# An AdaLN block with attention and a gated mixture of experts: q's three parts stored once and loaded in three blocks, the last unit's attention in two halves of the tokens, and small steps of the opening and of the gate at other places

## The chip, the core and the metric

The kernel is written by hand for one core of a Trainium2 chip, without a scheduler: every engine walks the same list of steps, and semaphores hold them together. The metric is the device time of one execution in microseconds (us). The kernel before was timed in 3 runs: median 715.97 us, 715.92 to 716.66.

## The reference, cut to what matters

```python
mod = (silu(c) @ wmod).reshape(4, 6, 1, 128)        # sa, ca, ga, sb, cb, gb
h = layernorm(x) * (1 + ca) + sa                     # x: 4 batches, 512 tokens, 128 features
q, k, v = heads(h @ Wq + bq), heads(h @ Wk + bk), heads(h @ Wv + bv)      # 16 heads of 8
att = softmax(causal(q @ k.T / sqrt(8))) @ v
x = x + ga * (att @ Wmix + bmix)
h = layernorm(x) * (1 + cb) + sb
logits = h.mean(axis=1) @ gate_w.T + gate_b          # 4 experts, the best 2 of each batch
for each batch, for its two best experts e:          # weight w[b, e] = softmax(logits)[e]
    y = encoder_layer_e(h)    # full attention, 16 heads; ln1; relu FFN 128-512-128; ln2
    moe += w[b, e] * y
x = x + gb * moe
```

## The kernel before, in words

**Units.** The work is cut into 12 units. Units 0 to 3 (kind A) are the causal attention of one batch each, units 4 to 11 (kind B) the encoder layer of one chosen expert on one batch. `NU` is 12, and u counts bodies from -2 to 12.

**Bodies, ticks and slots.** Each body has 16 ticks of 4 slots. In body u, TensorE (PE) computes for unit u the transposed scores of 4 heads a tick ("T", `key_scores`, 128 keys by 512 queries, fewer in kind A) and the product with v ("P", `attention_product`, one tick later), ScalarE (ACT) the exponentials between them (L836). Ahead of that, PE computes scores by queries ("S", `score_tile`, L1002) whose row maxima VectorE (DVE) takes (L1285 masked, kind A; L1288, kind B); ticks 8 to 15 of body u do this for groups 0 and 1 of unit u+1, ticks 0 to 7 for groups 2 and 3 of unit u. A group g is 4 of the 16 heads. The maxima of a group are split into three bf16 parts by GpSimd (POOL, `split_max`, steps `mx0` to `mx3`), transposed by PE (`off0` to `off3`, L1055), copied by ACT (L855) and sent by a DMA into three rows of the stack of q (`load_off`, L451); T of that group waits for it.

**Parts and stacks.** For accuracy q and k are each split into three bf16 parts (`q`, `k`, `q2`, `k2`: ACT L914 and L918, POOL L735, L737, L741). The scores need each part of q against each part of k, 9 x 8 = 72 contraction rows a head. So q's parts are written to DRAM three times and k's three times (`store_parts`, steps `scrq` and `scrk`, L520; `store_first_parts` for unit 0, in two halves of the features, L533), and read back as stacks of 72 rows by 4 heads (`load_stack`, steps `stk0` to `stk3`, L507), one DMA for q and one for k a group. All these DMAs, and nearly all others, are issued by SyncE (SP) in the order of the steps; a step that waits holds up the ones behind it.

**Other steps of a body.** LayerNorms, projections, transposes (`O0`, `O1`, `aT`, `opA`, `opB`, `x1T`), the FFN (`ff0` to `ff3`, `out0` to `out3`), and for kind A the gate: `gsum`, `gate`, `rank`, `pick`, `sel`. Each step stands in a table as (tick, slot, name); every engine runs its share of it at that place. PE's products for them use the four PSUM banks of `shared` in turn with the score tiles.

**Opening.** Body -1 only fills the pipeline (`OPENING_PLACES`, `OPENING_ITEMS`): unit 0's group 0 is scored straight from f32 (L999), group 1 from the stack, and `warm1`, `warm2` are products whose result nobody reads. In it `store_first_parts(1)`, the second half of unit 0's stores, comes behind `stk1` and `stk0`; unit 1's parts wait for it, on POOL too (`q` waits for `scr_out`).

**End.** Body 12 holds no attention of its own, only the last product of unit 11 and the rest of its layer, one step behind the other. From ln1 on it runs in two halves of the tokens (`last_normalise`, `last_half`); `keep_warm` puts more unread products on PE.

## Time and profile before

| | |
|---|---|
| median of 3 runs | 715.97 us (715.92 to 716.66) |
| the profiled execution, its own time | 715.32 us |
| its span, first to last instruction | 713.5 us |
| PE busy | 670.9 us, 94% of the span |
| DVE busy | 525.2 us, 74% |
| ACT busy | 457.4 us, 64% |
| POOL busy | 307.4 us, 43% |
| mean granted TensorE clock | 0.995 of full |
| DMA | 81788 packets, 78.76 MB; queue of SP and ACT 38.3% of 16 engines |

The profile is of one execution, whose own time is 1.8 us over its span. PE's busy time counts overlapping matmuls once and includes their way through the array, so a busy share near 1 says that PE had always something in it, not that it was at its peak. A line number is one of the listing above.

### The profile page before, as it was taken

Reading aid. Unit: us, or ns where it says so; the run is one execution under the profiler, and the core shown is the slowest. Engines: PE = TensorE matmul, PEld = TensorE weight load, DVE = VectorE, ACT = ScalarE, POOL = GpSimd, SP = SyncE. Lnnn points to the kernel's source line nnn. Section 1 sums busy time; section 2 is a strip of 40 time slices with the busy share of each in tenths; the row PEclk is TensorE's granted clock in tenths of the full one; section 3 lists DMA queues with packets and bytes.
Section 4 is the critical chain, followed back from the end, with each engine's and each line's share of the span. In section 5 each row is a group of like instructions: output and inputs, shape, how many; then the busy total and the mean of one; then the engine's idle time right before and its main releaser. Section 6 shows DMA issues by size and latency. Waiting matters only on the chain.

```text
span 713.5 us, 13034 instructions
## 1 busy us (share of the span) xinstructions
PE 670.9 (94%) x4218; PEld 289.4 (41%) x4218; DVE 525.2 (74%) x1444; ACT 457.4 (64%) x977; POOL 307.4 (43%) x675
## 2 busy tenths in 40 slices
PE   6889999899999999999999999999999999999995
PEld 3434454444543422434434334343443433433344
DVE  5666787868689888868777876886877787688025
ACT  2156757566566677685786677668578666666742
POOL 6444357063170360283273355428327344242444
PEclk9999999999999999999999999999999999999998
DMA  2772542925618218316413721621551352132010
GB/s 75 197 218 66 179 97 69 263 69 159 160 53 236 77 58 251 107 34 184 132 36 91 223 63 41 205 79 35 183 167 35 93 165 67 35 82 58 2 56 16
DMA packets 81788, 78.76 MB, mean 110 GB/s; under 512 B 6580, under 2 KB 78388, under 8 KB 81720
## 3 DMA queue, kind: packets, MB, share of 16 engines
q1 hardware_dynamic: 81618, 77.90, 38.3%
q8 instruction: 34, 0.56, 0.3%
q14 instruction: 34, 0.28, 0.1%
q10 hardware_dynamic: 102, 0.02, 0.0%
HBM read 44.81 MB, written 32.52 MB: 108 GB/s over the span
## 4 chain that ended last, share of the span: by engine, by line
PE 74%; DVE 8%; ACT 6%; DMA 4%; issue 3%; POOL 3%; SPq 2%; POOLq 0%; DVEq 0%; ACTq 0%
PE pv_ps L1046 21%; PE st_ps L1020 17%; PE shared L1002 17%; PE shared L1085 6%; PE shared L1096 4%; ACT probs L836 3%; DVE neg_max L1288 3%; PE shared L1089 3%; DMA qstk<-off_rows 2%; PE shared L1079 1%; PE shared L1073 1%; DMA k_scratch<-k_parts 1%; PE st_ps L1023 1%; ACT att_u L847 1%; DMA x_in<-in_x 1%
## 5 line engine op out<-in xcount | busy, mean ns | idle before, releaser
L836 ACT ACTIVATE probs<-st_ps 128x512 f32<-128x512 f32 (+3 forms) x768 | 372.8, 544 | 151.0 <-PE st_ps L1020 103.6
L1288 DVE TENSOR_REDUCE neg_max<-shared 128x1 f32<-128x512 f32 x512 | 327.0, 683 | 74.3 <-PE shared L1002 70.6
L1020 PE MATMUL st_ps<-qstk,kstk 75*128 75x512 bf16 (+3 forms) x768 | 257.1, 354 | 15.7 <-ACT probs L836 13.0
L1002 PE MATMUL shared<-kstk,qstk 72*128 72x512 bf16 (+3 forms) x752 | 239.4, 356 | 4.4 <-DMA kstk<-k_scratch 1.9
L1046 PE MATMUL pv_ps<-probs,vpad 128*32 128x512 f32 (+3 forms) x1536 | 185.0, 554 | 0.7 <-ACT probs L836 0.7
L1285 DVE CUSTOM_DVE_ANT_0 masked<-shared,mask_q 128x128 bf16<-128x128 f32 (+3 forms) x256 | 113.3, 486 | 39.0 <-PE shared L1002 36.9
L1002 PEld LDWEIGHTS shared<-kstk,qstk 72*128 72x128 bf16 x752 | 71.4, 98 | 164.9 <-DVE neg_max L1288 73.5
L1020 PEld LDWEIGHTS st_ps<-qstk,kstk 75*128 75x128 bf16 x768 | 74.4, 98 | 90.8 <-ACT probs L836 38.0
L668 POOL CAST max_cols<-neg_max 128x16 bf16<-128x16 f32 x48 | 9.4, 196 | 116.2 <-DVE neg_max L1288 74.9
L679 POOL TENSOR_SCALAR var_e<-mv 128x4 f32<-128x4 f32 x22 | 5.0, 227 | 120.6 <-DVE mv L1230 120.2
L1046 PEld LDWEIGHTS pv_ps<-probs,vpad 128*32 128x32 f32 x1536 | 30.2, 108 | 63.8 <-ACT probs L836 35.2
L1023 PE MATMUL st_ps<-mask_k,id_b 128*128 128x128 bf16 x256 | 54.4, 220 | 0.0
L764 POOL TENSOR_TENSOR x_pre<-h_post,rows_post 128x512 f32<-128x512 f32 x8 | 10.2, 1273 | 58.9 <-DMA x_post<-out_x 40.5
L1096 PEld LDWEIGHTS shared<-w_post,hid 128*128 128x128 f32 x256 | 32.7, 192 | 3.9 <-issue 1.7
L1096 PE MATMUL shared<-w_post,hid 128*128 128x128 f32 x256 | 33.8, 277 | 0.0
L1023 PEld LDWEIGHTS st_ps<-mask_k,id_b 128*128 128x128 bf16 x256 | 25.3, 99 | 11.0 <-issue 2.0
L1085 PE MATMUL shared<-x_T,w_post 128*128 128x512 f32 x56 | 28.8, 594 | 0.0
L1399 DVE TENSOR_TENSOR t<-shared,x 128x128 f32<-128x128 f32 x32 | 9.2, 287 | 26.1 <-PE shared L1096 26.1
L948 ACT ACTIVATE hid<-shared,w_post 128x512 f32<-128x512 f32 x28 | 19.3, 691 | 8.9 <-PE shared L1085 8.9
L680 POOL TENSOR_TENSOR rstd<-var_e,minus_half 128x4 f32<-128x4 f32 x22 | 22.8, 1037 | 1.8
L1319 DVE RECIPROCAL recip<-shared 128x32 f32<-128x32 f32 x24 | 8.6, 357 | 19.1 <-PE shared L1079 18.2
L847 ACT ACTIVATE att_u<-pv_ps 128x512 f32<-128x512 f32 x24 | 14.3, 598 | 11.5 <-PE pv_ps L1046 11.5
(183 smaller groups left out, 668.4 us busy)
## 6 DMA issues: line engine op xcount, KB each, us to landing
qstk<-q_scratch SPq DMA_DIRECT2D x48, 288.0 KB
kstk<-k_scratch SPq DMA_DIRECT2D x48, 288.0 KB
q_scratch<-q_parts SPq DMA_DIRECT2D x33, 384.0 KB, 3.4
k_scratch<-k_parts SPq DMA_DIRECT2D x33, 384.0 KB, 4.4
w_post<-in_w_exp SPq DMA_DIRECT2D x8, 579.5 KB, 5.1
rows_post<-in_rows_exp SPq DMA_DIRECT2D x8, 384.0 KB, 3.6
w_in<-in_w_exp SPq DMA_DIRECT2D x8, 193.0 KB, 4.4
q_scratch<-q_parts SPq DMA_DIRECT2D x6, 192.0 KB, 4.3
```

The costliest lines, as they stand in the source:

```text
L680: c.link(pool_tt(rstd0[:, i, :], var_e[:, i, :], minus_half[:, :], ALU.pow))
L836: nc.scalar.activation(probs[:, tick % PBUF, slot, lo:S], st_ps[:, (NJ * tick + slot) % RING, lo:S], ACT.Exp, scale=SCALE).then_inc(exp_do ...
L847: nc.scalar.activation(att_u[:, gp, :], pv_ps[:, :], ACT.Copy).then_inc(ev_done, 1)
L1002: nc.tensor.matmul(dst[:, 0:keys], qstk[0:KROWS, h, t * P:(t + 1) * P], kstk[0:KROWS, h, 0:keys], start=True, stop=True).then_inc(s_full, 1)
L1020: ins = nc.tensor.matmul(st_ps[:, i % RING, lo:S], kstk[0:KALL, h, key * P:(key + 1) * P], qstk[0:KALL, h, lo:S], start=True, stop=(b.step ...
L1023: ins = nc.tensor.matmul(st_ps[:, i % RING, lo:lo + P], id_b[:, :], mask_k[:, :], start=False, stop=True)
L1046: ins = nc.tensor.matmul(pv_ps[32 * j:32 * j + 32, lo:S], vpad[:, key, g, j, :], probs[:, s % PBUF, j, lo:S], start=(key == 0 and g % 2 == 0),
L1085: nc.tensor.matmul(bank(b, name), w, src, start=True, stop=True).then_inc(misc_full, 1)
L1089: return lambda t, dst: nc.tensor.matmul(dst, src[:, t * P:(t + 1) * P], w, start=True, stop=True)
L1096: ins = nc.tensor.matmul(bank(b, name)[:, 0:D], hid[:, c, t * P:(t + 1) * P], w_post[:, i:i + D], start=(c == 0), stop=(c == FC - 1))
L1285: ins = v.tensor_tensor_reduce(masked[:, n % BANKS, 0:keys], scores, mask_q[:, S - keys:S], -1.0, -MASKED, ALU.add, ALU.min, found)
L1288: ins = v.tensor_reduce(found, scores, AX.X, ALU.max, negate=True)
```

## The change

1. **q's parts.** They are written once (`q_dram` is [2, P, PARTS, S]) and read three times; k's copies now stand in three blocks, one a part. The stack's rows are ordered block by block, 24 rows each, so one stack is loaded by six DMAs (three of q, three of k) instead of two; every count of `stk_in` becomes `LOADS["stk"]` = 6 DMAs.
2. **Opening.** The second half of unit 0's stores gets a step of its own, `scr1`, right behind `stk1` and ahead of `stk0` (which goes from (4, 2) to (12, 0)); `v`, `vp0` to `vp2` and `mx0` go earlier, `no1` later; the gate's constants (DVE) go from `vp2` to `off0`; one `warm1` goes from (14, 0) to (13, 0); `k2` and `scrk` of unit 1 go into body 0.
3. **Gate.** The gate of unit 2 goes from ticks 11 to 13 of body 3 to ticks 1 to 5 of body 4.
4. **FFN of unit 10** (body 11): its four evictions go from ACT to DVE.
5. **Last unit.** The eviction of the attention sum, the transposes `aT`, their eviction and `opB` go in halves of the tokens, and `last_normalise` starts on the first half when that is there. Three of the `keep_warm` products of 256 columns are dropped.

```diff
 OPENING_PLACES = {
-    "stk1": (4, 1), "stk0": (4, 2), "ln1s": (8, 3), "ln1a": (9, 1), "nm1": (9, 1), "no1": (9, 3),
...
+    "stk1": (4, 1), "stk0": (12, 0), "ln1s": (8, 3), "ln1a": (9, 1), "nm1": (9, 1), "no1": (11, 3),
+    "mx0": (11, 2), "off0": (11, 3), "stk2": (12, 1), "v-": (11, 3), "v": (11, 3), "vp0": (12, 3), "vp1": (13, 3),
+    "vp2": (14, 3), "hT-": (12, 2), "hT": (12, 2), "q": (13, 2), "k": (14, 2), "q2": (15, 0), "scrq": (15, 1),
 }
...
+OPENING_LATER = {"k2": (0, 0), "scrk": (0, 1)}
+GATE_LATER = {"gsum": (1, 3), "gate": (2, 2), "rank": (3, 2), "pick": (4, 2), "sel": (5, 0)}
...
+def on_act(u, name):
+
+    return name in BY_ACT and not (u == NU - 1 and name[0:2] == "ff")
...
+pass_on(BODIES[1], BODIES[2], OPENING_LATER)
+pass_on(BODIES[5], BODIES[6], GATE_LATER)
...
-        scratch = [2, P, PARTS, PARTS, S]
-        q_dram = nc.dram_tensor("q_scratch", scratch, BF16).ap()
-        k_dram = nc.dram_tensor("k_scratch", scratch, BF16).ap()
+        q_dram = nc.dram_tensor("q_scratch", [2, P, PARTS, S], BF16).ap()
+        k_dram = nc.dram_tensor("k_scratch", [2, PARTS, P, PARTS, S], BF16).ap()
...
-                for dst, src in ((qstk, q_rows), (kstk, k_rows)):
-                    sp.dma_start(dst[0:KROWS, NJ * g:NJ * g + NJ, :], src[v % 2, g // 2, g % 2]).then_inc(stk_in[g], DMA)
+                heads = slice(NJ * g, NJ * g + NJ)
+                for a in range(PARTS):
+                    rows = slice(a * BLOCK, (a + 1) * BLOCK)
+                    sp.dma_start(qstk[rows, heads, :], q_rows[v % 2, g // 2, g % 2]).then_inc(stk_in[g], DMA)
+                    sp.dma_start(kstk[rows, heads, :], k_rows[v % 2, a, g // 2, g % 2]).then_inc(stk_in[g], DMA)
...
+                    if name == "q":
+                        sp.dma_start(dram[v % 2, :, i, :], parts[:, i, :]).then_inc(scr_out, DMA)
...
+                if b.u == NU:
+                    nc.scalar.activation(att_u[:, gp, 0:HALF], pv_ps[:, 0:HALF], ACT.Copy).then_inc(att_low, 1)
+                    nc.scalar.activation(att_u[:, gp, HALF:S], pv_ps[:, HALF:S], ACT.Copy).then_inc(ev_done, 1)
+                    return
...
+                elif not on_act(u, name) and name in ("ff0", "ff1", "ff2", "ff3"):
+                    c = int(name[2])
+                    full(b, name)
+                    i = W_POST - 3 - FC + c
+                    v.tensor_scalar(hid[:, c, :], bank(b, name), w_post[:, i:i + 1], 0.0, ALU.add, ALU.max)\
+                     .then_inc(dve_free, 1)
...
+            def last_rows_half(b, name):
+
+                if name == "aT-":
+                    keep_warm(1, HALF)
+                    evicted(pe, NU, "O0")
+                    for t in range(0, HT):
+                        ins = nc.tensor.transpose(half_aT[:, t * P:(t + 1) * P], attn[:, t, :], id_f[:, :])
+                    ins.then_inc(aT_low, 1)
...
+                elif name == "opB-":
+                    pe.wait_ge(aT_low_free, 1)
+                    pe.wait_ge(wp_in, (NU - NA) * DMA)
+                    for t in range(0, HT):
+                        ins = nc.tensor.matmul(half_op[:, t * P:(t + 1) * P], attn_T[:, t * P:(t + 1) * P], w_post[:, 0:D],
+                                               start=True, stop=True)
+                    ins.then_inc(op_low, 1)
...
-                src = bank_tokens(b, "opB")
-                full(b, "opB")
+                sources = (half_op.rearrange("p (t d) -> p t d", t=HT), bank_tokens(b, "opB")[:, HT:T, :])
```

**Where the order moves, SP in the opening (body -1).** Before: the loads of stack 1 and stack 0, six stores of q and k, the store of mod, then the first load of stack 2.

```order
L507 DMA qstk<-q_scratch 72x4x512 [waits first_out,kones_made]
L507 DMA kstk<-k_scratch 72x4x512
L507 DMA qstk<-q_scratch 72x4x512
L507 DMA kstk<-k_scratch 72x4x512
L533 DMA q_scratch<-q_parts 192x1x512
L533 DMA k_scratch<-k_parts 64x3x512
L533 DMA q_scratch<-q_parts 192x1x512
L533 DMA k_scratch<-k_parts 64x3x512
L533 DMA q_scratch<-q_parts 192x1x512
L533 DMA k_scratch<-k_parts 64x3x512
L555 DMA mod_scratch<-mod 4x768 [waits mod_made]
L507 DMA qstk<-q_scratch 72x4x512 [waits scr_out]
```

The same place of the changed kernel, from the last two of stack 1's six loads on.

```order
L534 DMA qstk<-q_scratch 24x4x512
L535 DMA kstk<-k_scratch 24x4x512
L565 DMA q_scratch<-q_parts 64x512
L567 DMA k_scratch<-k_parts 192x1x512
L565 DMA q_scratch<-q_parts 64x512
L567 DMA k_scratch<-k_parts 192x1x512
L565 DMA q_scratch<-q_parts 64x512
L567 DMA k_scratch<-k_parts 192x1x512
L589 DMA mod_scratch<-mod 4x768 [waits mod_made]
L534 DMA qstk<-q_scratch 24x4x512
L535 DMA kstk<-k_scratch 24x4x512
L534 DMA qstk<-q_scratch 24x4x512
```

The six stores now come right behind stack 1 (six loads of 24 rows), and stack 0's six loads follow them, just ahead of stack 2's.

**POOL, end of body -1, `split_max` of group 1 (`max_cols`) against unit 1's parts.** Before:

```order
L737 TENSOR_TENSOR k_r<-k_f,k_parts 128x512 [waits k_first_part]
L708 COPY vpad<-v_sb 128x4x4x8
L741 TENSOR_TENSOR q_parts<-q_r,q_parts 128x512 [waits q_part_ready]
L708 COPY vpad<-v_sb 128x4x4x8
L741 TENSOR_TENSOR k_parts<-k_r,k_parts 128x512 [waits k_part_ready]
L668 CAST max_cols<-neg_max 128x16 [waits max_done]
L669 TENSOR_TENSOR max_r<-neg_max,max_cols 128x16 [waits parts_chain]
L670 CAST max_cols<-max_r 128x16 [waits parts_chain]
```

And in the changed kernel:

```order
L771 TENSOR_TENSOR k_r<-k_f,k_parts 128x512 [waits k_first_part]
L742 COPY vpad<-v_sb 128x4x4x8
L775 TENSOR_TENSOR q_parts<-q_r,q_parts 128x512 [waits q_part_ready]
L702 CAST max_cols<-neg_max 128x16 [waits max_done]
L703 TENSOR_TENSOR max_r<-neg_max,max_cols 128x16 [waits parts_chain]
L704 CAST max_cols<-max_r 128x16 [waits parts_chain]
L706 TENSOR_TENSOR max_cols<-max_r,max_cols 128x16 [waits parts_chain]
L775 TENSOR_TENSOR k_parts<-k_r,k_parts 128x512 [waits k_part_ready]
```

The last part of k now comes behind the split of the maxima, not ahead of it.

**PE, body 12, from the last product of unit 11 to the first transposes of x1.** Before:

```order
L1046 MATMUL pv_ps<-probs,vpad 32x512 x4
L1103 MATMUL st_ps<-h_T,id_f 128x256
L1079 MATMUL shared<-id_f,att_u 128x128 x8
L1103 MATMUL st_ps<-h_T,id_f 128x256 x2
L1073 MATMUL shared<-id_f,attn 128x128 x4
L1103 MATMUL st_ps<-h_T,id_f 128x256
L1089 MATMUL shared<-w_post,attn_T 128x128 x4
L1103 MATMUL st_ps<-h_T,id_f 128x512 x4
L1108 MATMUL st_ps<-id_f,x_n 128x128 x2
```

And in the changed kernel:

```order
L1095 MATMUL pv_ps<-probs,vpad 32x512 x4
L1152 MATMUL st_ps<-h_T,id_f 128x256
L1128 MATMUL shared<-id_f,att_u 128x128 x8
L1152 MATMUL st_ps<-h_T,id_f 128x256
L1166 MATMUL st_ps<-id_f,attn 128x128 x2
L1172 MATMUL shared<-id_f,attn 128x128 x2
L1178 MATMUL st_ps<-w_post,attn_T 128x128 x2
L1185 MATMUL shared<-w_post,attn_T 128x128 x2
L1152 MATMUL st_ps<-h_T,id_f 128x512 x4
L1157 MATMUL st_ps<-id_f,x_n 128x128 x2
```

`aT` and `opB` are two pieces each, the first of each in a PSUM buffer of the scores, and fewer unread products (L1152) stand between them.

## Rows read from the trace of the kernel before

**Rows 1.** The profile page: parts 3 (DMA queues) and 6 (DMA issues).

```profile
q1 hardware_dynamic: 81618, 77.90, 38.3%
...
q_scratch<-q_parts SPq DMA_DIRECT2D x33, 384.0 KB, 3.4
```

**Rows 2.** Busy time by stretch: PE, PEld, DVE, ACT, POOL, granted clock, DMA share, GB/s.

```profile
26.00:35.00 9.00, 6.63 (x32) 3.45 (x31) 3.59 (x20) 2.33 (x4) 1.00 (x5) 1.00 0.95 261
...
44.20:47.60 3.40, 3.40 (x17) 1.02 (x16) 1.11 (x5) 0.87 (x2) 0.00 (x0) 0.52 1.06 370
...
209.00:225.00 16.00, 14.61 (x112) 6.13 (x110) 15.41 (x40) 8.42 (x26) 2.55 (x8) 1.00 0.56 176
...
300.00:400.00 100.00, 98.53 (x561) 39.28 (x560) 76.47 (x150) 70.19 (x137) 51.70 (x110) 1.00 0.36 105
```

**Rows 3.** The chain that ended last, opening: start us, length us, what.

```profile
21.46 3.00 DMA k_scratch<-k_parts
...
30.20 5.61 DMA k_scratch<-k_parts
```

**Rows 4.** Timeline of SP, opening: start us, length us, and what it is.

```profile
24.54 0.38 SPq L507 DMA_DIRECT2D qstk<-q_scratch  x1
...
27.52 0.62 SPq L533 DMA_DIRECT2D q_scratch<-q_parts  x1
...
35.83 0.31 SPq L507 DMA_DIRECT2D qstk<-q_scratch  x1
```

**Rows 5.** Timeline of the opening, PE and POOL; in brackets the idle time before.

```profile
35.96 0.61 POOL L735 CAST q_parts<-q_f 128x512 bf16<-128x512 f32 x1 [7.57 <-DMA k_scratch<-k_parts]
...
41.06 0.23 PE L1002 MATMUL shared<-kstk,qstk 72*128 72x128 bf16 x1 [1.93 <-DMA kstk<-k_scratch]
...
41.38 1.16 POOL L741 TENSOR_TENSOR k_parts<-k_r,k_parts 128x512 bf16<-128x512 f32 x1
...
43.59 0.23 PE L1055 MATMUL shared<-id_b,max_cols 128*128 128x128 bf16 x1 [1.35 <-POOL max_cols L672]
```

**Rows 6.** Timeline of PE, bodies 2 and 3: T of group 1.

```profile
142.32 0.39 PE L1020 MATMUL st_ps<-qstk,kstk 75*128 75x512 bf16 x1 [0.78 <-DMA qstk<-off_rows]
...
188.00 0.39 PE L1020 MATMUL st_ps<-qstk,kstk 75*128 75x512 bf16 x1 [1.35 <-DMA qstk<-off_rows]
```

**Rows 7.** Timeline of SP and PE, body 2: stack 3, its row DMA, first use.

```profile
134.47 0.75 SPq L507 DMA_DIRECT2D kstk<-k_scratch  x1
...
136.54 0.79 SPq L451 DMA_DIRECT2D qstk<-off_rows  x1
...
143.83 0.28 PE L1002 MATMUL shared<-kstk,qstk 72*128 72x128 bf16 x2
```

**Rows 8.** Timeline of DVE, body 3 (gate) and body 4.

```profile
210.98 0.22 DVE L1341 COPY h_sum_b<-h_sum 128x128 f32<-128x128 f32 x1
...
220.52 0.16 DVE L1384 TENSOR_REDUCE wsel<-pick_w 128x2 f32<-128x8 f32 x1
...
240.86 0.69 DVE L1329 TENSOR_TENSOR t<-shared,mod_post 128x512 f32<-128x512 f32 x1 [1.23 <-PE shared L1089]
```

**Rows 9.** Timeline of PE, body 11, tick 9, behind an FFN eviction on ACT.

```profile
672.36 0.39 PE L1020 MATMUL st_ps<-qstk,kstk 75*128 75x512 bf16 x1 [0.62 <-ACT probs L836]
```

**Rows 10.** Timeline of body 12, ACT, PE and DVE.

```profile
688.37 0.60 ACT L847 ACTIVATE att_u<-pv_ps 128x512 f32<-128x512 f32 x1 [1.19 <-PE pv_ps L1046]
...
691.79 0.69 ACT L929 ACTIVATE attn_T<-shared,w_post 128x512 f32<-128x512 f32 x1 [2.82 <-PE shared L1073]
...
693.52 3.60 PE L1103 MATMUL st_ps<-h_T,id_f 128*128 128x512 f32 x8
693.73 0.42 DVE L1432 TENSOR_TENSOR t<-shared,x_pre 128x256 f32<-128x256 f32 x1 [2.47 <-PE shared L1089]
...
697.78 0.44 PE L1108 MATMUL st_ps<-id_f,x_n 128*128 128x128 f32 x2 [0.66 <-DVE x_n L1450]
...
698.26 0.56 ACT L860 ACTIVATE x_T<-st_ps,w_post 128x256 f32<-128x256 f32 x1 [5.78 <-PE st_ps L1108]
```

More of the change, by code:

```diff
@@ L151, in score, with pass_on @@
         return knd, v, 2 + tick // T if tick < 8 else (tick - 8) // T
+def pass_on(src, dst, places):
+    src.items = [i for i in src.items if i[2] not in places]
+    dst.items += [(*places[name], name, src) for name in places]
 BODIES = [Body(u) for u in range(-2, NU + 1)]
+pass_on(BODIES[1], BODIES[2], OPENING_LATER)
+pass_on(BODIES[5], BODIES[6], GATE_LATER)
+for body in BODIES:
+    body.items.sort(key=lambda i: (i[0], i[1]))
 def walk(slot_step, item):
@@ L512, in store_parts @@
                 for g in range(NQ):
-                    wait(sp, stk_in[g], (v - 1) * 2 * DMA)
+                    wait(sp, stk_in[g], (v - 1) * LOADS["stk"] * DMA)
                 for i in range(PARTS):
@@ L861, in evict_x1T, with evict_aT @@
                                             scale=w_post[:, W_POST - 2:W_POST - 1])
+            def evict_aT(cols, src):
+                return nc.scalar.activation(attn_T[:, cols], src, ACT.Identity, bias=w_post[:, W_POST - 3:W_POST - 2])
             def evict_ff(c, cols, src):
@@ L1109, in turn_x1 @@
                 return ins
+            def last_rows_half(b, name):
+                if name == "aT-":
+                    keep_warm(1, HALF)
[3 more added lines that the diff above has]
+                    ins.then_inc(aT_low, 1)
+                elif name == "aT":
+                    evicted(pe, NU, "O1")
+                    wait_for_bank((NU, "aT"))
+                    for t in range(HT, T):
+                        ins = nc.tensor.transpose(bank(b, "aT")[:, t * P:(t + 1) * P], attn[:, t, :], id_f[:, :])
+                    ins.then_inc(misc_full, 1)
+                elif name == "opB-":
[5 more added lines that the diff above has]
+                    ins.then_inc(op_low, 1)
+                else:
+                    evicted(pe, NU, "aT")
+                    wait_for_bank((NU, "opB"))
+                    for t in range(HT, T):
+                        ins = nc.tensor.matmul(bank(b, "opB")[:, t * P:(t + 1) * P], attn_T[:, t * P:(t + 1) * P],
+                                               w_post[:, 0:D], start=True, stop=True)
+                    ins.then_inc(misc_full, 1)
             def last_half(b, name):
@@ L1169, in item @@
                             keep_warm(1, S // 2)
-                        pe.wait_ge(ev_done, 2 * u)
+                        if u == NU and what == "O0":
+                            pe.wait_ge(att_low, 1)
+                        else:
+                            pe.wait_ge(ev_done, 2 * u)
                     in_bank(b, name, turn_att(int(what[1])))
+                elif u == NU and what in ("aT", "opB"):
+                    last_rows_half(b, name)
                 elif what == "aT":
-                    if first and u == NU:
-                        keep_warm(2, S // 2)
                     evicted(pe, u, "O0" if first else "O1")
@@ L1431, in last_normalise @@
                 for p, tiles in enumerate(halves):
-                    ins = v.tensor_tensor(t2[:, tiles, :], src[:, tiles, :], x_pre[:, tiles, :], ALU.add)
+                    if p == 0:
+                        dve.wait_ge(op_low, 1)
+                    else:
+                        full(b, "opB")
+                    ins = v.tensor_tensor(t2[:, tiles, :], sources[p], x_pre[:, tiles, :], ALU.add)
                     if p == 0:
```

66 lines of the change are left out of this document (41 added, 25 removed), and 3 rows, old and new, of the table OPENING_PLACES.

## The prediction

> **What bounds the kernel now.** I read the busy time by stretch first. In the middle of the run PE has something in it for 98.5 of 100 us at the full granted clock, against 76 us of DVE and 70 of ACT [rows 2]; nothing in the change takes a product off PE there, so units 5 to 10 should stay as they are. What can move is where PE is not that full. There are five such places, read from the chain of waits and the timelines:
>
> - the opening, where PE stands 1.93 us for stack 2 and then 1.35 us for POOL's maxima, and POOL itself stood 7.57 us for the last store of unit 0's parts [rows 5]. That store is on the chain that ended last, for 5.61 us from its issue at 30.20 [rows 3]. Right after these two stands the granted clock is 0.52, so about the 1.2 GHz level, for 3.4 us [rows 2];
> - bodies 2 and 3, where T of group 1 waits 0.78 and 1.35 us for its rows' DMA [rows 6];
> - the end of body 3, where DVE is busy 15.4 of 16 us and PE 14.6 [rows 2];
> - the FFN of body 11, where an eviction on ACT holds up the exponentials and PE stands 0.62 us [rows 9];
> - body 12, where each step waits for the one before [rows 10].
>
> **The change, part by part.** The sum is made against the profiled execution, 715.32 us.
>
> *DMA traffic.* A unit stored 3 x 384 KB of q, now 3 x 128 KB: 768 KB less a unit, at one packet a KB some 9200 of 81618 packets over 12 units [rows 1]. Where the DMA engines are full they move 261 GB/s [rows 2], so 768 KB are 3.0 us of a full queue. Against it stand four more load DMAs a stack, 16 a unit, all on SP. A load's issue took 0.31 to 0.38 us in a free queue [rows 4] and 0.75 in a full one [rows 7]: 1.5 to 3.0 us later for the last piece of each stack, data unchanged.
>
> *Opening.* Before, the last of the second half's stores landed at 30.20 + 5.61 = 35.8, behind two stacks (1152 KB) and its own 1152 KB. Now one stack (576) and 3 x (64 + 192) = 768 KB are ahead: 960 KB less, 3.8 us at 261 GB/s. Issue sets a nearer limit: from 24.54 [rows 4] six loads at 0.4 and five stores at 0.62 bring the last store's issue to 30.0, and a store in a short queue took 3.0 us [rows 3], so 33.0: 2.8 us earlier. SP then issues stack 0 (6 x 0.4) and starts stack 2 near 33.8 instead of 35.83; its six pieces end near 36.2 against 36.6, but with nothing but stack 0 ahead of them and no unit 1 stores beside them. I take its landing 1.4 us earlier than 41.06; ends are 2.0 (the earlier first issue) and -1.5 (four pieces more at 0.38, nothing saved). The second stand then goes as well: the maxima no longer stand behind `k_parts` (1.16 us [rows 5]), the gate's constants sit in an idle stretch of DVE, and POOL may start unit 1's parts when the stores have landed, before 35.96. So 1.4 + 1.2 = **-2.6 us**. What is late next is the exponentials' pace in tick 1.
>
> *Clock.* With one stand of some 2 us instead of two of 3.3 together I expect PE to keep the 2.4 GHz level. Half the clock for 3.4 us cost at most 1.7 us; the stretch is partly bound by ACT and DVE, so I take **-1.2**; ends 0 and -1.7.
>
> *Bodies 1 to 3.* Before, SP's queue at the start of body 2 held q's and k's stores, three more stores and the stack; the row DMA was issued at 136.54 and landed at 142.3, just when T waited for it [rows 6, 7]. Issue now comes 1.5 later by the stack's pieces; the queue is 3.0 us shorter. The two stands, 2.1 us, need 0.8 and 1.35 us: they just go. Ends: half comes back (-1), and -2.8 if a wait of DVE for x_in in body 1 shortens too. I take **-2.1**. Stack 3 has the least room of all stacks: last piece issued 134.47, first used 143.83 [rows 7]; these 9.4 us hold the 3.0 more, as stack 2's landing under load took 5.2 (35.83 to 41.06 [rows 4, 5]).
>
> *Gate.* It is 18 small DVE instructions, 0.22 us for the first and 0.16 for the last [rows 8], with 0.19 as a mean 3.4 us. In body 3 DVE bounds, so up to 3.4 us go there; PE's own 14.6 of 16 us leaves at least 1.4. I take -2.7. In body 4 they fall among scores of kind B, where DVE has stands of 1.23 us for PE [rows 8] but also full ticks, and ACT must wait for the logits in the midst of its exponentials: +1.2. Net **-1.5**, ends 0 and -3.
>
> *FFN of body 11.* Four evictions leave ACT for an idle DVE. Two stands like the 0.62 us [rows 9] go at best; PE's own load (two products of 512 columns a tick) is next: **-0.6**, ends 0 and -1.2.
>
> *Last unit.* Half an eviction costs more than half: 256 columns took 0.56 us, where 512 take 0.60 to 0.69 [rows 10]. O0 starts when half of the sum is out, about 0.2 earlier. Then, for the first half of the tokens: two transposes (0.3 us) as soon as the first half of attn is there (690.3), an eviction of 0.5, two products (0.5), and DVE can add at about 692.0 instead of 693.73. From there to the transposes of x1 4.05 us pass [rows 10]; nothing in them changes. The four warm products (3.60 us) now begin at about 692.4 and end at 696.0, no later than x1 is there. **-1.7**, ends -1.0 and -2.0.
>
> Sum: -2.6 - 1.2 - 2.1 - 1.5 - 0.6 - 1.7 = -9.7, so 705.6 for the profiled execution. The runs' median stands 0.65 us above it (715.97 against 715.32), hence **706.3 us**.
>
> **A rule weighed against it.** The rows show that small transfers overlap: six stores, issued one behind the other, and the last landed 3.0 us after its own issue [rows 3]. The Trainium skill, DMA: Bandwidth & Descriptors, in its section on the anatomy of one DMA, gives each DMA a fixed cost of about 2 us besides its bytes. If the six pieces of a stack paid that one after the other, each stack would come 8 us later: 8 us for each of the two awaited stacks of the opening and some 4 in each of bodies 1 to 4, an estimate of 744 us instead of 706.3. If the cost is only the wait of the last piece, the sum stays. By this trace it overlaps; a milder form of it, from rows alone, is the third rival.
>
> **The rivals.**
>
> 1. *The opening's waits only change places.* SP issues 12 loads and 6 stores where it issued 4 and 6; if stack 2 lands no earlier, PE stands before it for longer, as the work ahead of it got shorter, and the clock falls as before. For it: stack 2's last issue moves only 0.4 us. Against: DMA was 0.95 full in this stretch [rows 2]. Price: 0.8 us left of the opening's 3.8, 709.3. Chance 0.20.
> 2. *The gate and the row DMAs give nothing.* DVE's 3.4 us return whole in body 4, and body 3's row DMA, issued later, is waited for as before. Price +3.6: 709.9. Chance 0.17; with rival 1 together (712.9) another 0.03.
> 3. *Six pieces cost more than the stores save (slower).* Place: SP's queue at the opening and the starts of bodies 1 to 4. It decides when a piece takes over 0.75 us in a full queue, as 4 x 0.75 = 3.0 is what the shorter stores give. At 0.75 each, stacks 1 and 2 of the opening land 3.0 us later and the row DMAs of bodies 1 to 3 some 1.6 later each: +3.0 + 4.8, none of the 5.9 saved (opening, clock, bodies 1 to 3), and gate, FFN and end still give 3.8: 715.97 + 4.0 = 720.0. Chance 0.05.
> 4. *Little is left*: what is gained at one place is lost to a later wait, 715 to 716. Chance 0.04.
>
> **How the numbers follow.** My own case has 0.51; its own range is 703.5 to 708.5. Three runs can tell 0.2%, 1.4 us, from no change. Below 702.8 would take nearly every term at its far end (under 0.1); above 711.5 lie rivals 3 and 4 and most of both together (0.1). So 702.8 to 711.5. Faster by over 0.2% (under 714.5) are my case, rivals 1 and 2 and both: 0.91; within 0.2% 0.04; slower 0.05.
>
> **What would show it.** In the profile after: packets near 72400 on the first queue; a first half of stores landing near 24, the second near 33; PE's stand before the first S from stack 2 ending at about 39.7, no stand for the maxima, the transpose of the maxima near 41.0 instead of 43.59 and no stretch at 0.5 behind it; no wait for off_rows on PE in bodies 2 and 3; DVE at the end of body 3 no longer in the chain; the bodies of units 5 to 9 as long as they were; the first add of body 12 3.6 us behind the start of the attention sum's eviction, where it was 5.36 [rows 10]. The prediction is wrong if a wait for kstk appears in any body past the opening, if the bodies of kind B change length, or if the end shrinks by under a microsecond.

## The result and the profile after

The changed kernel took 712.59 us (median of 8 runs, 710.52 to 723.46; 711.9 without the longest, which the ratio leaves out), the kernel before 715.94 in the same series (8 runs): a ratio of 0.9943, 95% interval 0.9921 to 0.9966. Run again later beside three experiments it gave 712.35 (12 runs) against 716.05, 0.9938 (0.9914 to 0.9963). So it is faster, by 0.6% (0.5% by the medians), and not by the 1.3% that was forecast: 712.6 lies outside the range of 702.8 to 711.5, and so does 711.9. The profiled execution took 711.17 us with a span of 709.2; the repetition's 714.70 with 712.8. In some executions of the kernel before and of several experiments the mean granted clock is 0.982 to 0.988 and the time some 4 us above the others (six of `end_only`'s twelve, five of `gate_only`'s, none of the changed kernel's repetition), so these two medians stand above their traces: without such executions they are 713.4 against 715.6 for the kernel before, and 715.7 against 715.1.

To see where the time goes I read from the trace when the first product P of each body starts; the differences are the bodies' lengths (us). The column of body 11 ends at the last group of P, the next one begins there. Inside a body I count the intervals between the first products of its ticks. The expectations below name these by ticks: tick 3 of bodies 1 to 3 is the third interval; ticks 1, 2, 4, 9 and 11 elsewhere are counted from 0, so the second, third, fifth, tenth and twelfth; tick 1 of the opening is the first of body 0.

| | to P of body 1 | body 1 | 2 | 3 | 4 | 5 to 10 | 11 | last P to end | span |
|---|---|---|---|---|---|---|---|---|---|
| before | 87.6 | 46.4 | 45.1 | 48.7 | 54.1 | 356.2 | 49.1 | 26.3 | 713.5 |
| changed | 84.5 | 46.1 | 45.6 | 44.9 | 58.6 | 356.1 | 48.6 | 24.8 | 709.2 |
| changed, again | 87.9 | 46.1 | 45.6 | 44.9 | 58.6 | 356.3 | 48.7 | 24.7 | 712.8 |

Three things stand out. Body 3 gave 3.8 us and body 4 took 4.5 back. Body 2 got longer, though its third interval is 0.9 shorter (3.6 for 4.5). And one program has an opening of 84.5 us in one execution and 87.9 in the next.

The page of the changed kernel, DMA queue and issues, against [rows 1]: 6900 packets fewer, q's store a third of its bytes, and its landing after 1.8 us instead of 3.4.

```profile
q1 hardware_dynamic: 74706, 68.48, 34.3%
...
k_scratch<-k_parts SPq DMA_DIRECT2D x33, 384.0 KB, 3.4
...
q_scratch<-q_parts SPq DMA_DIRECT2D x33, 128.0 KB, 1.8
```

The changed kernel's opening, timeline of PE, against [rows 5]: the stand for stack 2 is 0.69 us instead of 1.93, the one for the maxima 0.73 instead of 1.35.

```profile
40.12 0.28 PE L1051 MATMUL shared<-kstk,qstk 72*128 72x128 bf16 x2 [0.69 <-DMA kstk<-k_scratch]
...
42.08 0.23 PE L1104 MATMUL shared<-id_b,max_cols 128*128 128x128 bf16 x1 [0.73 <-POOL max_cols L706]
```

The same place in the repetition: no stand for the maxima, but 3.22 us for stack 2, which is there later than in the kernel before.

```profile
41.51 0.40 PE L1051 MATMUL shared<-kstk,qstk 72*128 72x128 bf16 x2 [3.22 <-DMA kstk<-k_scratch]
```

Busy time by stretch (columns as in [rows 2]): first the changed kernel, then the repetition. The number behind POOL's is the granted clock.

```profile
39.00:48.00 9.00, 7.58 (x69) 3.60 (x67) 6.18 (x31) 6.50 (x17) 4.14 (x9) 1.00 1.01 264
164.40:167.80 3.40, 3.40 (x16) 0.97 (x17) 1.78 (x12) 1.75 (x5) 0.00 (x0) 0.50 0.32 94
229.20:232.60 3.40, 3.40 (x15) 1.33 (x15) 1.54 (x6) 1.12 (x4) 0.02 (x1) 0.50 0.01 2
```

```profile
41.50:48.30 6.80, 6.79 (x34) 3.29 (x35) 2.75 (x16) 3.24 (x8) 0.72 (x2) 0.50 1.02 281
```

In both traces PE runs at the 1.2 GHz level in body 2 and again in body 4, where the kernel before ran at 2.4. The opening differs: the repetition has 6.8 us at that level behind its stand of 3.22; the profiled execution was at it from 17.6 to 21.0. There PE reached stack 2 1.1 us later, and stack 2 was there 1.4 us earlier (its last load went out at 35.32 us, and at 36.20 in the repetition), so PE stood only 0.69 us, and the clock stayed up. A stretch near 17 us alone does not bring that: `opening_only` had one too, stood 2.04 us, and the clock fell again.

Body 4 of the changed kernel, ACT, then PE. ACT stands 2.80 us for the gate's shifted logits, with exponentials queued behind them; PE then lacks probabilities, and a product that takes about 1 us takes 1.93.

```profile
228.11 0.21 ACT L987 ACTIVATE lexp<-lsh 128x4 f32<-128x4 f32 x1 [2.80 <-DVE lsh L1430]
228.22 2.04 ACT L870 ACTIVATE probs<-st_ps 128x512 f32<-128x512 f32 x4
```

```profile
228.86 0.39 PE L1069 MATMUL st_ps<-qstk,kstk 75*128 75x512 bf16 x1 [0.86 <-ACT probs L870]
229.18 1.93 PE L1095 MATMUL pv_ps<-probs,vpad 128*32 128x512 f32 x8
```

The end, against [rows 10]: ACT's first half of the attention sum, DVE's first add, PE's transposes of x1.

```profile
685.58 0.38 ACT L882 ACTIVATE att_u<-pv_ps 128x256 f32<-128x256 f32 x1 [1.19 <-PE pv_ps L1095]
```

```profile
689.40 0.42 DVE L1520 TENSOR_TENSOR t<-st_ps,x_pre 128x256 f32<-128x256 f32 x1 [1.16 <-PE st_ps L1178]
```

```profile
693.46 0.44 PE L1157 MATMUL st_ps<-id_f,x_n 128*128 128x128 f32 x2
```

From the eviction's start to the add 3.82 us pass, where it was 5.36, and from the add to the transposes 4.06, as before (4.05). Of the four unread products of 256 columns ahead of the add two remain: three calls are gone, and one stands in a new place.

Body 2, ACT's wait in the gate of unit 1 and PE's stand behind it, in the kernel before (ACT, PE) and in the changed kernel (ACT, PE): they are alike, and only behind the second does the clock fall.

```profile
167.52 0.20 ACT L938 ACTIVATE lexp<-lsh 128x4 f32<-128x4 f32 x1 [1.25 <-DVE lsh L1351]
```

```profile
168.26 0.34 PE L1020 MATMUL st_ps<-qstk,kstk 75*128 75x384 bf16 x1 [0.71 <-ACT probs L836]
```

```profile
163.11 0.21 ACT L987 ACTIVATE lexp<-lsh 128x4 f32<-128x4 f32 x1 [1.25 <-DVE lsh L1430]
```

```profile
163.85 0.34 PE L1069 MATMUL st_ps<-qstk,kstk 75*128 75x384 bf16 x1 [0.72 <-ACT probs L870]
```

### The profile page after: what moved, and what is told of

It is laid out like the page before. It is cut to its first block, busy times and chain, and to the rows that moved or that the text cites. A ratio compares the mean times of both kernels' runs of the same rounds, so it can differ in the third digit from the quotient of the medians.

```text
span 709.2 us, 13222 instructions
## 1 busy us (share of the span) xinstructions
PE 669.9 (94%) x4214; PEld 290.1 (41%) x4214; DVE 529.4 (75%) x1448; ACT 455.7 (64%) x975; POOL 309.0 (44%) x675
## 4 chain that ended last, share of the span: by engine, by line
PE 80%; DVE 8%; ACT 6%; issue 3%; POOL 2%; DMA 0%; POOLq 0%; SPq 0%; DVEq 0%; ACTq 0%
PE pv_ps L1095 22%; PE shared L1051 18%; PE st_ps L1069 18%; PE shared L1134 6%; PE shared L1145 4%; ACT probs L870 4%; PE shared L1138 3%; DVE neg_max L1367 2%; PE shared L1128 2%; PE shared L1048 1%; PE st_ps L1072 1%; PE shared L1122 1%; DVE masked L1364 1%; ACT att_u L885 1%; PE st_ps L1152 1%
## 5 line engine op out<-in xcount | busy, mean ns | idle before, releaser
L1095 PEld LDWEIGHTS pv_ps<-probs,vpad 128*32 128x32 f32 x1536 | 30.3, 108 | 63.7 <-ACT probs L870 35.6
L1145 PE MATMUL shared<-w_post,hid 128*128 128x128 f32 x256 | 33.8, 277 | 0.0
L997 ACT ACTIVATE hid<-shared,w_post 128x512 f32<-128x512 f32 x24 | 16.6, 690 | 8.2 <-PE shared L1134 8.2
L1364 DVE DVE_READ_ACCUMULATOR2_ANT neg_max<- 128x1 f32 x256 | 21.1, 82 | 0.0
```

Source lines behind the costliest of these rows:

```text
L1095: ins = nc.tensor.matmul(pv_ps[32 * j:32 * j + 32, lo:S], vpad[:, key, g, j, :], probs[:, s % PBUF, j, lo:S], start=(key == 0 and g % 2 == 0),
L1145: ins = nc.tensor.matmul(bank(b, name)[:, 0:D], hid[:, c, t * P:(t + 1) * P], w_post[:, i:i + D], start=(c == 0), stop=(c == FC - 1))
L1364: ins = v.tensor_tensor_reduce(masked[:, n % BANKS, 0:keys], scores, mask_q[:, S - keys:S], -1.0, -MASKED, ALU.add, ALU.min, found)
```

## The experiments

Every kernel was timed in five rounds beside the kernel before. All in one table; the ratio is to the kernel before, with its 95% interval, and the lengths are from the trace, as above.

| kernel | median us (runs) | before | ratio | to body 1 | body 1 | 2 | 3 | 4 | 11 | end |
|---|---|---|---|---|---|---|---|---|---|---|
| gate_back | 709.63 (6) | 716.06 | 0.9888 (0.9852 to 0.9925) | 87.4 | 46.1 | 45.6 | 47.2 | 54.1 | 48.7 | 24.7 |
| exp_late | 708.28 (6) | 716.06 | 0.9875 (0.9839 to 0.9912) | 86.9 | 45.6 | 43.6 | 44.9 | 55.9 | 48.7 | 24.8 |
| both_gate | 708.59 (6) | 716.06 | 0.9878 (0.9847 to 0.9910) | 86.8 | 45.6 | 43.7 | 47.2 | 54.1 | 48.7 | 24.8 |
| gate_only | 717.46 (12) | 716.05 | 1.0025 (0.9997 to 1.0053) | 88.1 | 46.4 | 44.7 | 46.2 | 57.0 | 49.2 | 26.3 |
| exp_only | 714.57 (12) | 716.05 | 0.9971 (0.9945 to 0.9997) | 87.1 | 46.1 | 44.6 | 48.5 | 54.1 | 49.2 | 26.3 |
| opening_only | 714.86 (12) | 716.06 | 0.9969 (0.9939 to 0.9999) | 85.7 | 46.3 | 44.9 | 48.9 | 54.1 | 49.3 | 26.3 |
| act_stack0 | 712.97 (12) | 716.06 | 0.9931 (0.9905 to 0.9956) | 87.0 | 46.2 | 45.5 | 44.9 | 57.0 | 48.7 | 24.7 |
| warm_gap | 711.09 (8) | 716.06 | 0.9920 (0.9889 to 0.9951) | 84.8 | 46.1 | 44.2 | 44.9 | 58.5 | 48.7 | 24.8 |
| before_warm | 714.34 (12) | 715.56 | 0.9970 (0.9950 to 0.9990) | 87.7 | 46.1 | 44.9 | 49.0 | 54.1 | 49.3 | 26.2 |
| parts_only | 713.75 (12) | 716.06 | 0.9964 (0.9939 to 0.9988) | 86.9 | 46.1 | 44.1 | 47.2 | 54.1 | 49.0 | 26.3 |
| end_only | 716.61 (12) | 716.06 | 0.9983 (0.9952 to 1.0013) | 87.4 | 46.3 | 44.9 | 48.9 | 54.0 | 48.9 | 24.7 |
| exp_warm | 706.39 (6) | 716.05 | 0.9857 (0.9825 to 0.9889) | 83.9 | 45.6 | 43.6 | 44.9 | 55.9 | 48.7 | 24.8 |
| exp_warm_q3 | 710.03 (6) | 715.56 | 0.9906 (0.9874 to 0.9939) | 86.9 | 46.5 | 44.9 | 46.0 | 55.9 | 48.7 | 24.8 |

### The gate

The theory: the gate's new place costs more than the old one, because ACT's exponential of the logits stands ahead of softmax exponentials and DVE gets to the logits late. `gate_back` undoes the move:

```diff
-GATE_LATER = {"gsum": (1, 3), "gate": (2, 2), "rank": (3, 2), "pick": (4, 2), "sel": (5, 0)}
+GATE_LATER = {}
```

> The changed kernel with the gate of unit 2 back at ticks 11 to 13 of body 3. Theory A (the gate's new place costs more than its old one): the trace of the changed kernel shows ticks 1, 2 and 4 of body 4 longer by 4.5 us and the end of body 3 shorter by 2.3 us, so moving the gate back gives 2.2 us: a span of 707.0 against 709.2, no stretch near 229 us at half the granted clock, and body 4 as in the kernel before. Rival B (body 4 got longer through the six-piece loads of its stacks, whatever the gate does): the long ticks of body 4 stay, and the end of body 3 gets longer again, 711.5. Rival C (the stretches at half clock fall where they like from one execution to the next): the sum of all changes at 0 to 1 us, with a stretch at half clock somewhere else.

Theory A holds for the gate: body 4 is 54.1 us again, body 3 is 2.3 longer, and the median is 2.7 to 3.0 us lower than the changed kernel's (712.35 and 712.59). The traced span is 710.0 and not 707.0, as this execution's opening took 2.9 us longer than that of the changed kernel's first trace. Body 2 keeps its stretch at half the clock (167.4 to 170.8 us), so that one is not the move's.

`exp_late` keeps the move, and lets ACT take the exponential one step later, in the gates of all units:

```diff
-                elif name == "gate":
+                elif name == "rank":
                     act.wait_ge(lsh_ready, u)
```

> The changed kernel, but ACT takes the exponential of the gate's logits one step later, at rank (tick 3 of body 4) instead of gate (tick 2). Theory A1 (ACT's wait of 2.80 us for the logits in the midst of its exponentials starves PE of 0.86 us, and the clock falls after that): the wait falls under 0.5 us, no stretch at half clock near 229 us, and ticks 1 to 4 of body 4 are 1.5 to 3 us shorter: span 706.2 to 707.7. Rival A2 (the loss is DVE's 3.4 us of small work alone, which make the row maxima late): ACT's wait goes but PE then waits for DVE, and the span stays within 0.5 us of 709.2.

ACT's wait is gone (timeline of ACT, body 4),

```profile
230.47 0.19 ACT L987 ACTIVATE lexp<-lsh 128x4 f32<-128x4 f32 x1
```

and the clock stays up where it fell before (by stretch, the same kernel).

```profile
228.00:232.00 4.00, 4.00 (x29) 2.30 (x28) 3.85 (x11) 2.84 (x7) 1.30 (x2) 1.00 0.17 47
```

The median is 708.28, 4.1 to 4.3 us under the changed kernel's, as low as A1 had it, with more behind it: the twelfth interval of bodies 1 and 2 is 0.5 and 0.8 us shorter than in the kernel before, and body 2's stretch at half clock went too, so that body 2 takes 43.6 us instead of 45.6. A2 holds for a rest: body 4 is still 1.8 us longer than before, 0.4 in the second interval and 1.4 in the fifth, where PE waits for DVE's row maxima:

```profile
240.36 0.39 PE L1051 MATMUL shared<-kstk,qstk 72*128 72x512 bf16 x1 [0.69 <-DVE neg_max L1367]
```

`both_gate` puts the two edits together.

> The changed kernel with the gate of unit 2 back in body 3 and the exponential of the gate's logits one step later on ACT, in every unit. If the gate's two costs are apart (DVE's work in body 4, still 1.8 us there with the later exponential, against 2.3 us at the end of body 3; and the clock after ACT's wait, 1 to 3 us), this gives the same as the later exponential alone to 0.5 us: 708.3 to 709. If the gate's place in body 3 was held up by the same wait of ACT, bodies 1 to 3 get shorter too and it is the better place: 706.5 to 707.5.

The first case: 708.59 and 708.28 are one time. With the exponential out of the way the gate costs about the same in body 3 as in body 4 (101.3 us for both bodies together against 100.8).

`gate_only` moves the gate in the kernel before, and nothing else; `exp_only` moves ACT's exponential alone (the diff as in `exp_late`).

> The kernel before with the gate of unit 2 in ticks 1 to 5 of body 4, and nothing else. Theory A: the same trade as in the changed kernel, the end of body 3 2.3 us shorter, ticks 1, 2 and 4 of body 4 2.9 us longer, or 4.5 where the clock falls to half behind ACT's wait: 0.6 to 2.2 us slower, a median of 716.6 to 718.2. Rival (what the prediction held): 1.5 us faster, 714.5.

717.46: the step that the prediction had at -1.5 us costs 1.4 by the medians, with an interval that just reaches no change, and 0.4 in the two bodies of the trace. That it costs anything by itself is not shown; that it does not give 1.5 us is. Body 4 went from 54.1 to 57.0, with ACT's wait and PE's stand again, but this time the clock stayed up; body 3 gave 2.5, 0.2 of it in its third interval (ACT, PE, then by stretch).

```profile
232.41 0.21 ACT L948 ACTIVATE lexp<-lsh 128x4 f32<-128x4 f32 x1 [2.79 <-DVE lsh L1361]
...
233.16 0.39 PE L1030 MATMUL st_ps<-qstk,kstk 75*128 75x512 bf16 x1 [0.86 <-ACT probs L846]
...
233.20:237.00 3.80, 3.80 (x27) 2.25 (x28) 2.96 (x8) 3.02 (x7) 1.73 (x2) 1.00 0.16 41
```

> The kernel before with the gate's exponential on ACT one step later and nothing else. Theory A (ACT's wait for the logits stands among its exponentials in every gate, in the kernel before too): tick 11 of bodies 1 and 2 0.5 and 0.8 us shorter as in the changed kernel with this edit, and some 0.5 in body 3: -1.5 us or more, a median of 714.5 or less. Rival B (the wait only costs where DVE is late, in body 4 of the changed kernel): 715.5 to 716.5.

714.57, theory A, at the edge of its interval: the twelfth interval is 0.5 and 0.8 us shorter in bodies 1 and 2. The 0.5 expected in body 3 isn't there (its 0.2 are in the third interval).

### The opening

`act_stack0`: in `gate_back` the opening's chain of waits runs through SP's own issues from 24.5 to 36.1 us, then 4.8 us to the landing of stack 2. So let ACT issue six of them, and SP leave them out:

```diff
+                if u == -1 and name == "stk1":
+                    act.wait_ge(kones_made, 1)
+                    act.wait_ge(first_out, LOADS["scr"] * DMA)
+                    for a in range(PARTS):
+                        rows = slice(a * BLOCK, (a + 1) * BLOCK)
+                        act.dma_start(qstk[rows, 0:NJ, :], q_rows[0, 0, 0]).then_inc(stk_in[0], DMA)
+                        act.dma_start(kstk[rows, 0:NJ, :], k_rows[0, a, 0, 0]).then_inc(stk_in[0], DMA)
...
```

> The changed kernel, but in the opening the six loads of stack 0 are issued by ACT (idle there from 20 to 27.8 us in two of the runs so far) instead of SP. Theory A (SP's own row of issues, 12 loads at 0.42 us, sets when stack 2 lands): stack 2's last load is issued some 2.5 us earlier, near 33.6 us where it was 36.11, PE's stand before the first S from stack 2 falls from 2.9 us to under 1, and the median falls by 1.5 to 3 us against the changed kernel's 712.6. Rival B (the full DMA queue or the landing of the second half's stores sets it): stack 2 lands where it did, near 41 us, and nothing is gained, or the stores come later as ACT's loads stand beside them: 712 to 714.

Rival B: 712.97, nothing gained. SP was free at 30.8 us, but the second half's stores had not landed, and the first load of stack 2 went out later than in `gate_back` (34.02); stack 1, beside ACT's loads, came late as well. SP, then PE:

```profile
35.09 0.31 SPq L534 DMA_DIRECT2D qstk<-q_scratch  x1
```

```profile
32.90 0.34 PE L1060 MATMUL shared<-kstk,qstk 72*128 72x128 bf16 x3 [2.48 <-DMA kstk<-k_scratch]
```

So with SP's chain of issues cut short, the landing of the stores is next, and it comes later. The Trainium skill, DMA: Bandwidth & Descriptors, in the section on issuing engines, says that DMAs issued by different engines run on the same 16 DMA engines, and that spreading them saves only the time of issuing; this trace agrees, with stack 1 awaited for 2.48 us where `gate_back` shows no wait for it.

`warm_gap` leaves the landing alone, and keeps PE at work in front of it:

```diff
         if u == 0:
-            items = [i for i in items if i[2] not in ("stk3", "loadA")]
+            items = [i for i in items if i[2] not in ("stk3", "loadA")] + [(0, 0, "warm3")]
```

> The changed kernel with three more unread products of 512 columns (2.6 us at the full clock) on PE in tick 0 of body 0, ahead of its wait for stack 2. Theory A (the stand before stack 2, 2.9 to 3.5 us in two runs, is followed by 7 us at half the granted clock, and this costs the next tick 1 to 1.7 us and the first product 1 us): with PE at work there the clock stays at 1.00 from 39 to 48 us, and the opening ends 1.5 to 2.5 us earlier than it does in those runs: median near 711. Rival B (the clock falls there anyway, or the exponentials set the pace): same time, or up to 1 us slower as the products delay T of tick 0.

As theory A had it: stack 2 lands at 40.98, as late as ever, the clock stays up, and the opening ends at 84.8 instead of 86.8 to 87.9 in four other traces with this opening. The median fell 1.3 to 1.5 us, but the two intervals overlap, and the changed kernel's first trace had 84.5 without the products, so this run alone does not decide; `exp_warm` below does. (The trace counts each of the three f32 products twice.)

```profile
37.61 2.79 PE L1221 MATMUL pv_ps<-w_mod,id_f 128*128 128x512 f32 x6
...
40.98 0.28 PE L1051 MATMUL shared<-kstk,qstk 72*128 72x128 bf16 x2 [0.30 <-DMA kstk<-k_scratch]
```

`before_warm` has the same three products in the kernel before.

> The kernel before with three more unread products in tick 0 of body 0 and nothing else. Theory A (the two stands of 1.93 and 1.35 us let the clock fall for 3.4 us and that costs tick 1 of unit 0 1.2 us): no stretch at half clock near 44 us, tick 1 2.4 to 2.6 us instead of 3.6, 1.0 to 1.3 us faster, a median near 714.9. Rival B (the second stand, for the maxima behind k's last part on POOL, is not covered by the products and lets the clock fall all the same): within 0.5 us of the kernel before.

1.2 us by the median (ratio 0.9970, up to 0.9990), as A had it, and the first interval of body 0 took 2.6 us instead of 3.6. The trace as a whole gained nothing: it had its stretch at half clock at 19.6 to 23.0 us, ahead of the products.

`opening_only` and `parts_only` take the change's parts alone.

> The kernel before with only the opening's steps at their new places (stores before stack 0, earlier v and vp, k2 and scrk in body 0, gate constants later), q's parts still stored three times and stacks in two pieces. Theory A (the opening's gain of 3 us is mostly the earlier issue of the second half's stores and the maxima that no longer stand behind k's last part): 1.5 to 2.5 us of it are here, a span near 711.5, with one clock step only. Rival B (without 768 KB less of stores the full DMA queue keeps stack 2 as late as it was): under 0.7 us gained, stack 2 still lands near 41 us.

1.2 us by the median, between the two theories. This run also shows that the issue alone does not set when stack 2 lands. Its last load went out at 33.95 us, 2.2 earlier than in the kernel before, and stack 2 still came at 40.81, after a stand of 2.04 us and with 3.4 us at half clock behind it. The kernel before (SP), then `opening_only` (SP, PE, by stretch):

```profile
36.19 0.42 SPq L507 DMA_DIRECT2D kstk<-k_scratch  x1
```

```profile
33.95 0.42 SPq L519 DMA_DIRECT2D kstk<-k_scratch  x1
...
40.81 0.28 PE L1014 MATMUL shared<-kstk,qstk 72*128 72x128 bf16 x2 [2.04 <-DMA kstk<-k_scratch]
...
41.40:44.80 3.40, 3.40 (x21) 1.47 (x18) 1.47 (x10) 2.50 (x6) 1.29 (x2) 0.51 1.02 274
```

> The kernel before with q's parts stored once and the stacks loaded in six pieces, and nothing else of the change. Theory A (the shorter stores pay and the pieces cost nothing that matters): the waits for the row DMA in bodies 2 and 3 go (0.9 and 1.5 us shorter, 0.3 in body 1) and the opening's stack 2 comes some 1 us earlier: 3 to 4 us, a span near 710. Rival B (the pieces cost as much as the stores save, and the gain in bodies 1 to 3 of the changed kernel came with the other moves): within 1 us of the kernel before, and a wait for off_rows in body 3 stays.

2.3 us by the median, 3.7 by the trace: no wait for the row DMA in bodies 2 and 3, the third interval there 0.9 and 1.5 us shorter. The stand for stack 2 is 1.98 us: the shorter stores made nothing earlier here.

`after_again` is the changed kernel itself.

> The changed kernel itself once more, beside the three others, for a second trace of the same program. If the opening's gain hangs on the clock from one execution to the next: either a stretch at half clock near 17 us and none near 40 us, and unit 0 ends near 84.5 us, or the other way round, and it ends near 87 us; the median near 712. If the opening is the same in every execution of this program, unit 0 ends at 84.5 us again, and the openings of the other kernels were later for a reason of their own.

The second branch: a stretch at half clock behind 41.5 and none near 17, and 87.9 us.

### The end, and all together

> The kernel before with the change's last two parts alone: body 11's four FFN evictions on DVE, and the last unit's attention in halves. If they are apart from the rest: tick 9 of body 11 0.4 us shorter, the time from the last P to the end 24.8 us instead of 26.3, together -1.9 us, a median of 714.1. Rival: the clock at the end falls earlier as fewer unread products are left, and takes it back: 715.5 to 716.

The trace has both terms, 0.4 in the tenth interval of body 11 and 1.6 behind the last P. The median does not show them, for the reason given with the result; the interval, -0.5% to +0.1%, takes in both the 1.9 us expected and no change, so by the times nothing is decided.

`exp_warm` is the changed kernel with the edits of `exp_late` and `warm_gap`.

> The changed kernel with both edits that helped: the gate's exponential on ACT one step later, and three more unread products in tick 0 of body 0. If the two losses are apart: 708.3 (the later exponential alone) less the 2.1 us that unit 0 ended earlier with the products in the trace (84.8 against 86.9 us), so a median of 706.2 to 707, no stretch at half the granted clock before the end. Rival: the clock falls somewhere else as PE gets ahead, 708.

706.39, the fastest of all: 1.4% under the kernel before, and 6.0 to 6.2 us under the changed kernel. Against `exp_late`, which lacks only the three products, it is 1.9 us, and the mean granted clock is 0.996 to 0.999 in all six executions, where `exp_late`'s six have 0.991 to 0.994. PE reaches the first S of stack 2 with no wait, and the clock is full until 699.8 us (the opening, PE, then by stretch).

```profile
39.99 0.28 PE L1051 MATMUL shared<-kstk,qstk 72*128 72x128 bf16 x2
```

```profile
39.00:48.00 9.00, 8.90 (x74) 4.03 (x73) 5.60 (x29) 5.29 (x15) 2.26 (x7) 1.00 0.94 261
```

`exp_warm_q3` takes q's parts out of that kernel again: three stores of q, two loads a stack.

> The kernel exp_warm (median 706.39) with q's parts stored three times and the stacks in two pieces again, as before. Theory A (the parts give what the bodies show: 0.3, 0.9 and 1.5 to 1.7 us in tick 3 of bodies 1 to 3, and under 1 us in the opening): 2.7 to 3.7 us slower than exp_warm, a median of 709.1 to 710.1, tick 3 of body 3 back at 5.1 us. Rival B (in the opening SP's longer row of issues takes back what the bodies gain): under 1.5 us slower, 707 to 708.

3.6 us slower by the medians, as theory A had it, though the two stand in different series. Its traced execution, the longest of its six, is 6.4 us over that of `exp_warm`: 3.3 us in bodies 1 to 3, where the row DMA is awaited again (the third interval of body 3 is 4.7 us, not the 5.1 expected),

```profile
142.02 0.39 PE L1060 MATMUL st_ps<-qstk,kstk 75*128 75x512 bf16 x1 [1.11 <-DMA qstk<-off_rows]
...
186.75 0.39 PE L1060 MATMUL st_ps<-qstk,kstk 75*128 75x512 bf16 x1 [0.97 <-DMA qstk<-off_rows]
```

and 3.0 in the opening, where theory A had under 1: stack 0, now behind the longer stores, is late as well, and 3.4 us at half clock follow from 39.5.

```profile
38.14 0.38 PE L1060 MATMUL st_ps<-qstk,kstk 75*128 75x512 bf16 x1 [1.97 <-DMA kstk<-k_scratch]
```

## Why the prediction was wrong

The direction was right, and the size was missed by 6.3 us. Two of its steps failed, the gate and the opening with its clock; two edits that touch nothing else of the change give 6.0 to 6.2 us back. Rivals 1 and 2 together were priced at 712.9 with a chance of 0.03. The measured time is there, but in part by luck, as rival 2 was wrong on the row DMAs, and the falls of the clock in bodies 2 and 4 were in no rival.

- **Gate, forecast -1.5, in the trace +2.2** (-2.3 in body 3, +4.5 in body 4). This step failed in both traces of the changed kernel alike. The -2.7 for body 3 was near. The +1.2 for body 4 ("ACT must wait for the logits in the midst of its exponentials") named the wait, but the 4.5 us have three parts. 1.8 us stay when ACT's wait is gone (`exp_late`, `exp_warm`): DVE's small steps make the row maxima late, and PE waits 0.69 us for them in the fifth interval; the forecast let DVE's stands take most of these steps. Some 1.1 us more come with ACT's wait of 2.80 us, which starves PE for 0.86 (`act_stack0` and `gate_only`, 57.0 us). The last 1.6 come where the clock falls behind it for 3.4 us, as in three traces (both of the changed kernel, `warm_gap`) and not in the other two. Rival 2 held this half (3.4 us back in body 4), but not the clock, and was wrong on its other half, the row DMAs.
- **Opening and clock, forecast -2.6 and -1.2.** The trace of the changed kernel gives -3.1, the repetition +0.3, and `gate_back`, `exp_late` and `both_gate`, with the same opening, -0.2, -0.7 and -0.8. Rival 1 is what mostly happened. The forecast of the stores was good: the last is issued at 30.2 to 30.3 us and lands at 32.9 to 33.0 (`gate_back`, the repetition), where 30.0 and 33.0 were forecast, and stack 2 starts at 33.2 to 34.1, where 33.8 was. What failed is "I take its landing 1.4 us earlier than 41.06". Its last load is issued at 35.8 to 36.2 us in five traces with this opening (35.3 in the first of the changed kernel, 35.4 in `exp_warm`), where it was 36.19, and takes no less time to land, 4.9 to 5.3 us in those five (4.9 in the kernel before), although unit 1's first store is issued only at 39.3 to 39.7 us (38.0 before). The sum had 261 GB/s for the queue; in `gate_back` the DMA engines are 0.83 busy with loads alone and move 171 GB/s:

```profile
36.11 0.38 SPq L535 DMA_DIRECT2D kstk<-k_scratch  x1
...
40.96 0.23 PE L1051 MATMUL shared<-kstk,qstk 72*128 72x128 bf16 x1 [2.89 <-DMA kstk<-k_scratch]
...
35.00:39.50 4.50, 3.07 (x13) 1.21 (x11) 3.67 (x14) 2.93 (x5) 4.33 (x7) 1.00 0.83 171
```

PE's work ahead of it is shorter, so the stand grows from 1.93 [rows 5] to between 2.89 and 3.48 us. "One stand of some 2 us instead of two of 3.3 together I expect PE to keep the 2.4 GHz level" fell too, and not only because the stand was longer: `opening_only` has one stand of 2.04 us and `end_only` one of 1.85, and 3.4 and 6.9 us at half clock follow; a stand of 3 is followed by up to 7. The size of the clock's term was right, 1.2 us by the median of `before_warm`. Once the stand is filled the opening is as short as forecast: `exp_warm` opens 3.7 us earlier than the kernel before, though some of it is that execution's, as its last load of stack 2 went out 0.4 to 0.8 us earlier than in those five.

- **Bodies 1 to 3, forecast -2.1, in the trace -2.7** in the third interval (0.3, 0.9, 1.5). Right in mechanism and a little small; both waits for `off_rows` went, they are gone in `parts_only` too, and `exp_warm_q3` brings them back. No body past the opening shows a wait for `kstk`.
- **Body 2's later intervals, not in the sum, +1.4.** ACT waits in unit 1's gate as it did in the kernel before, 1.25 us, and PE behind it 0.72 (0.71 before), there without a fall of the clock; in four of the five traces that have the changed opening and parts and the gate's exponential at its old step, the clock falls behind it (not in `warm_gap`). With the exponential later it did not in the three traces that have this opening and these parts (`exp_late`, `both_gate`, `exp_warm`), and no trace of a kernel that lacks one of the two shows it. Why the earlier bodies' changes let it fall is open.
- **FFN, forecast -0.6, 0.4 to 0.5; last unit, forecast -1.7, 1.5.** Both as argued. The first add comes 3.82 us behind the eviction's start, where 3.6 was forecast.
- **DMA traffic.** 9.4 MB less, as forecast, but 6900 packets fewer, not 9200. The reading of the weighed rule in which a fixed cost per DMA adds up is not borne out (its terms, 16 and 16 us, give 738 us; the 744 needs the 5.9 us of savings lost as well). The Trainium skill, DMA: Bandwidth & Descriptors, takes these 2 us, in the section on the anatomy of one DMA, from DMAs that GpSimd issues; the loads here are SP's. What did add up is the issue, 0.42 us each on SP, one behind the other: it was in the sum, and it is why stack 2's last load goes out no earlier. It is not shown to set the landing. In the twelve traces in which PE stands for stack 2, it comes at 40.1 to 41.9 us, whether its last load was issued at 33.95 (`opening_only`) or at 37.26 (`parts_only`). What does set it is open.

With the two failing steps mended the sum is close: `exp_warm`'s trace is 10.0 us under the kernel before's, against 9.7 forecast. That the totals agree so well is in part luck, as 1.3 of it (ACT's waits in the gates of bodies 1 and 2) were never in the forecast, and stand where the gate gives 0.5 instead of 1.5.

## What to carry to other kernels

A small step moved to where an engine seems free is paid by the engine whose queue it waits in: look for what stands behind its wait, and put the wait where its data has long been there. A stand of PE costs its own length and, where the clock falls behind it, some 2 us more (1.6 in body 4, 2.0 to 3.1 in the opening by the traces, 1.9 by the medians of `exp_warm` and `exp_late`); unread products in it are worth their place even if the awaited transfer comes no sooner. When one DMA becomes six, count the issues of the queue up to the last piece of what is awaited, and do not take an earlier issue for an earlier landing: shorter work ahead of a moment that stays only lengthens the stand.
